# Moving three quarters of a product from the heads stage to the scores stage of a graph network kernel

**Profile.** How to read it: one execution, slowest core, us unless ns; L and a number is a source line. 1 busy time by engine, 2 the same in 40 slices (tenths; PEclk the granted TensorE clock), 3 DMA queues, 4 the chain that set the end, 5 groups by cost and what they waited for, 6 DMA issues and landing times. The chain is left out here.

```text
span 3875.8 us, 62219 instructions
## 1 busy us (share of the span) xinstructions
PE 3222.7 (83%) x14977; PEld 2411.6 (62%) x14977; DVE 2615.4 (67%) x6050; ACT 1295.7 (33%) x2956; POOL 2121.7 (55%) x2523
## 2 busy tenths in 40 slices
PE   6999999939999799999677996999500669985998
PEld 4888888826666577777424885788400137751776
DVE  5333333339999599999814997888412768853898
ACT  0111111118999466666442111222100112221232
POOL 1111111166665499998644774766585557755332
PEclk9999999969999899999888998999755889998999
DMA  3333333355554344444386775788300789988898
GB/s 115 118 116 117 114 118 117 113 164 153 162 164 148 122 144 141 141 144 144 134 271 232 217 218 160 238 259 259 110 6 5 275 267 309 310 280 304 281 296 261
DMA packets 391493, 702.12 MB, mean 181 GB/s; under 512 B 100282, under 2 KB 102889, under 8 KB 391274
## 3 DMA queue, kind: packets, MB, share of 16 engines
q1 hardware_dynamic: 325114, 509.29, 40.2%
q0 software_dynamic: 66288, 191.78, 16.5%
HBM read 406.03 MB, written 294.76 MB: 181 GB/s over the span
## 5 line engine op out<-in xcount | busy, mean ns | idle before, releaser
L436 DVE TENSOR_TENSOR sort_res<-sort_p_out,sort_bias 128x512 f32<-128x512 f32 x158 | 109.3, 692 | 390.0 <-PE sort_p_out L242 390.0
L242 PE MATMUL sort_p_out<-sort_w_hi,sort_xT_hi 128*128 128x512 f32 x948 | 370.9, 391 | 0.0
L242 PE MATMUL sort_p_out<-sort_w_lo,sort_xT_hi 128*128 128x512 f32 x948 | 370.8, 391 | 0.0
L539 POOL CAST sort_pos_i<-sort_rank 125x1 int32 (+1 forms) x80 | 17.0, 212 | 570.3 <-DVE sort_rank L425 513.5
L242 PE MATMUL sort_p_out<-sort_w_hi,sort_xT_lo 128*128 128x512 f32 x948 | 271.6, 408 | 0.0
L242 PEld LDWEIGHTS sort_p_out<-sort_w_lo,sort_xT_hi 128*128 128x128 f32 x948 | 178.3, 188 | 40.4
L242 PEld LDWEIGHTS sort_p_out<-sort_w_hi,sort_xT_hi 128*128 128x128 f32 x948 | 177.9, 188 | 39.6
L511 ACT COPY sort_res<-sort_p_out 128x512 f32<-128x512 f32 x79 | 46.4, 587 | 414.9 <-PE sort_p_out L242 414.9
L242 PEld LDWEIGHTS sort_p_out<-sort_w_hi,sort_xT_lo 128*128 128x128 f32 x948 | 166.5, 189 | 26.4
L2073 POOL DMA_INDIRECT scores_part<-uv,scores_idx x158 | 151.0, 956 | 36.8 <-DVE scores_raw L2098 14.5
L918 DVE COPY sums_res<-sums_p_sum 128x512 f32<-128x512 f32 x158 | 107.6, 690 | 92.9 <-DMA sums<-sums_res 68.6
(11 more groups left out here) (451 smaller groups left out, 10572.3 us busy)
## 6 DMA issues: line engine op xcount, KB each, us to landing
sums<-sums_res SPq DMA_DIRECT2D x237, 256.0 KB, 4.7
from_src<-sort_res SPq DMA_DIRECT2D x79, 256.0 KB, 2.0
from_dst<-sort_res SPq DMA_DIRECT2D x79, 256.0 KB, 2.6
from_x<-sort_res SPq DMA_DIRECT2D x79, 256.0 KB, 2.0
sums<-messages_res SPq DMA_DIRECT2D x79, 256.0 KB, 2.0
update_fx<-from_x SPq DMA_DIRECT2D x79, 256.0 KB, 2.6
x<-update_res SPq DMA_DIRECT2D x79, 256.0 KB, 4.2
conv_xt<-x SPq DMA_DIRECT2D x79, 256.0 KB, 3.0
```

The costliest lines, as they stand in the source:

```text
L242: ins = nc.tensor.matmul(out, x_half[:, i, :], w_half[:, j, :], start=n == 0, stop=n == len(products) - 1)
L436: nc.vector.tensor_tensor(res[n][s % 2][:, :], p_out[n][:, :], bias[n][:, :], ALU.add)\
```

**Timings so far.**

- time, median of 3: 3877.61 us (3877.43 to 3882.96)
- the profiled execution: 3877.47 us, its span 3875.8 us
- busy share PE, DVE, ACT, POOL: 83%, 67%, 33%, 55%
- heads stage, first product's matmul to last evacuation: 2433.2 to 2758.9 us
- scores stage, first gather to last gather's start: 2763.6 to 2973.9 us
- scores stage, last copy of the softmax's weights: 3018.4 us
- heads stage, VectorE's sums of the layer norm (L1019, L1022), of a tile: 0.68 and 0.18 us
- heads stage, VectorE's evacuation (L1949), of a tile: 0.68 us
- TensorE's granted clock, mean of the span: 0.926

**Reference program.**

```python
outs = []
for h in range(8):                                   # Ws: 8 x 512 x 64
    Wx = x @ Ws[h] + Wb[h]
    s = Wx[v_tgt] @ a_w[h, :d] + Wx[v_src] @ a_w[h, d:] + a_b[h]
    s = leaky_relu(s, negative_slope=0.2)
    alpha = _segment_softmax(s, v_tgt, n)            # over the edges of one target
    outs.append(segment_sum(alpha[:, None] * Wx[v_src], v_tgt, num_segments=n))
return stack(outs, axis=1).reshape(n, -1)
x3 = layernorm(x2 + attention(x2))
```

**Modification.** In the heads stage the product by Ws is done only for tiles 0, 4, 8 and so on (20 of 79). The 512x16 product is done for all of them, now from an unsplit float32 copy `xf` that ScalarE makes, by an unsplit matrix `wa`. The other 59 tiles are multiplied in the scores stage, which loads x2 again. There GpSimd reads the gather's indices where they lie and gathers into one large tile, all 158 in a row, without copies of indices between them. For the first 44 tiles VectorE makes the remainder `xT_lo` and evacuates the product; for the last 15 GpSimd makes it, behind its gathers, a matmul adds the bias, and ScalarE evacuates, while VectorE runs the softmax. TensorE and ScalarE do their steps of the softmax between those products (`next(softmax)`). The body of the stage is straight-line code.

```diff
+def add_halves(nc, out, x, s, w, start):
+    products = [(x.lo[s], w.hi[0], k) for k in range(KC)]
+    products += [(x.hi[s], half, k) for k in range(KC) for half in (w.lo[0], w.hi[0])]
+    for n, (x_half, w_half, k) in enumerate(products):
+        ins = nc.tensor.matmul(out, x_half[:, k, :], w_half[:, k, :], start=start and n == 0, stop=n == len(products) - 1)
+    return ins
...
 def head_products(nc, c, x1, y, g2, b2, stats2, head_weights, x2, wx, uv):
...
-                over_tiles(sp, NT, 4, (0, load), (4, store_x), (7, store))
+                over_tiles(sp, NT, 4, (0, load), (4, store_x), (6, store_uv), (7, store_out))
...
                 def rest(t, s):
-                    wait(dve, xT.hi_made, t + 1)
-                    wait(dve, product, t - 1)
-                    rest_of_blocks(nc, xT.lo[s % 2][:, :, :], p_turn[s % 2], xT.hi[s % 2][:, :, :]).then_inc(xT.made, 1)
+                    if s == 0:
+                        wait(dve, xT.hi_made, t + 4)
+                        wait(dve, product, t)
+                        rest_of_blocks(nc, xT.lo[0][:, :, :], p_turn[0], xT.hi[0][:, :, :]).then_inc(xT.made, 4)
...
+                def evacuate_uv(t, s):
+                    wait(dve, uv_product, t + 1)
+                    wait(dve, uv_stored[s % 2], landed(t, s % 2, 2) - 16)
+                    nc.vector.tensor_tensor(out_uv[s % 2][:, :], p_uv[s % 2][:, 0:2 * HEADS], bias_uv[:, :], ALU.add)\
+                        .then_inc(uv_made, 1)
...
-                over_tiles(dve, NT, 4, (1, norm_sums), (0, scale_y), (2, norm_scale), (5, evacuate), (3, rest))
+                over_tiles(dve, NT, 4, (1, norm_sums), (0, scale_y), (2, norm_scale), (4, evacuate_uv), (5, evacuate),
+                           (3, rest))
...
+                def multiply_uv(t, s):
+                    wait(pe, xf_made, t + 1)
+                    wait(pe, uv_made, t - 1)
+                    for k in range(KC):
+                        ins = nc.tensor.matmul(p_uv[s % 2][:, 0:2 * HEADS], xf[s % 2][:, k, :], wa[:, k, :],
+                                               start=k == 0, stop=k == KC - 1)
+                    ins.then_inc(uv_product, 1)
...
 def edge_softmax(...):
...
+        tiles = [t for t in range(NT) if t % 4]
+        BY_DVE = 44
...
+            def _(pe):
+                for w, _ in turned_weights:
+                    w.turn(pe)
+                softmax = softmax_on_pe(pe)
+                next(softmax)
+                for n in range(len(tiles) + 1):
+                    if n < len(tiles):
+                        pe.wait_ge(x_in[n % 4], 16 * (n // 4 + 1))
+                        wait_rest(pe, n - 2)
+                        wait(pe, xf_made, n - 1 - BY_DVE)
+                        turn_blocks(nc, c, p_turn[n % 2], xt[n % 4]).then_inc(x_turned, 1)
+                    if n > 0:
+                        m = n - 1
+                        wait_rest(pe, m)
+                        wait_out(pe, m - 2)
+                        if m >= BY_DVE:
+                            nc.tensor.matmul(p_out[m % 2][:, :], pick[:, :], bias_rows[:, :], start=True, stop=False)
+                        add_halves(nc, p_out[m % 2][:, :], xT, m % 2, w_halves, m < BY_DVE).then_inc(product, 1)
+                        if m > BY_DVE:
+                            next(softmax, None)
...
+            def _(pool):
+                for t in range(NET):
+                    for n, lst in enumerate(("src_list", "dst_list")):
+                        nc.gpsimd.indirect_dma_start(out=part[n][:, t, :], in_=uv[:, :], out_offset=None,
+                                                     in_offset=bass.IndirectOffsetOnAxis(ap=c[lst][:, t:t + 1], axis=0))\
+                            .then_inc(gathered[n], 16)
+                pool.wait_ge(xT.made, BY_DVE)
+                for n in range(BY_DVE, len(tiles)):
+                    pool.wait_ge(xf_made, n - BY_DVE + 1)
+                    pool.wait_ge(product, n - 1)
+                    nc.gpsimd.tensor_tensor(xT.lo[n % 2][:, :, :], xf[n % 2][:, :, :], xT.hi[n % 2][:, :, :],
+                                            ALU.subtract).then_inc(late_rest, 1)
...
             def _(dve):
...
+                for n in range(BY_DVE + 1):
+                    if n < BY_DVE:
+                        dve.wait_ge(xT.hi_made, n + 1)
+                        wait(dve, product, n - 1)
+                        rest_of_blocks(nc, xT.lo[n % 2][:, :, :], p_turn[n % 2], xT.hi[n % 2][:, :, :])\
+                            .then_inc(xT.made, 1)
+                    if n > 0:
+                        m = n - 1
+                        dve.wait_ge(product, m + 1)
+                        wait(dve, out_stored[m % 4], 16 * (m // 4))
+                        V.tensor_tensor(out[m % 4][:, :], p_out[m % 2][:, :], bias[:, :], ALU.add).then_inc(out_made, 1)
+
+                for n in range(2):
+                    dve.wait_ge(gathered[n], 16 * NET)
```

More of the change, by code:

```diff
@@ L1289, in use @@
         self.part = st.slots(st.sb, "part", 2, [P, D])
-        self.ab, self.wa = st.sb("ab", [P, HEADS]), st.sb("wa", [P, KC, 2 * HEADS])
-        self.part_made, self.reduced, self.wa_hi_made = (st.sem(n) for n in ("part_made", "reduced", "wa_hi_made"))
+        self.ab = st.sb("ab", [P, HEADS])
+        self.part_made, self.reduced = st.sem("part_made"), st.sem("reduced")
     def load(self, sp, Ws, Wb, a_w, a_b):
@@ L1874, in store_x, with store_uv, store_out @@
                     wait(sp, norm.made, t + 1)
[L1875 to L1880, removed]
-                over_tiles(sp, NT, 4, (0, load), (4, store_x), (7, store))
-                for n in range(3):
+                    sp.dma_start(rows(x2, t), res[s % 2][:, :]).then_inc(x_stored[s % 2], 16)
+                def store_uv(t, s):
+                    wait(sp, uv_made, t + 1)
+                    sp.dma_start(rows(uv, t), out_uv[s % 2][:, :]).then_inc(uv_stored[s % 2], 16)
+                def store_out(t, s):
+                    if s == 0:
+                        wait(sp, out_made, t + 4)
+                        sp.dma_start(rows(wx, t), out[:, :]).then_inc(out_stored, 16)
+                over_tiles(sp, NT, 4, (0, load), (4, store_x), (6, store_uv), (7, store_out))
+                for stored in (x_stored, uv_stored):
                     for s in range(2):
-                        sp.wait_ge(stored[n][s], 16 * len(range(s, NT, 2)))
+                        sp.wait_ge(stored[s], 16 * len(range(s, NT, 2)))
+                sp.wait_ge(out_stored, 16 * len(range(0, NT, 4)))
             @block.gpsimd
@@ L1939, in norm_scale @@
                     wait(dve, turned, t - 1)
-                    wait(dve, stored[0][s % 2], landed(t, s % 2, 2) - 16)
+                    wait(dve, x_stored[s % 2], landed(t, s % 2, 2) - 16)
                     norm.scale(dve, res[s % 2][:, :], yt[s][:, :], t, s % 2)
-                def evacuate(t, s):
[L1944 to L1952, removed]
-                over_tiles(dve, NT, 4, (1, norm_sums), (0, scale_y), (2, norm_scale), (5, evacuate), (3, rest))
+                def evacuate_uv(t, s):
[3 more added lines that the diff above has]
+                        .then_inc(uv_made, 1)
+                def evacuate(t, s):
+                    if s == 0:
+                        wait(dve, product, t + 4)
+                        wait(dve, out_stored, 4 * t)
+                        nc.vector.tensor_tensor(out[:, :], p_out[:, :], bias[:, :], ALU.add).then_inc(out_made, 4)
+                over_tiles(dve, NT, 4, (1, norm_sums), (0, scale_y), (2, norm_scale), (4, evacuate_uv), (5, evacuate),
+                           (3, rest))
             @block.scalar
@@ L1964, in copy_turned @@
                     wait(act, turned, t + 1)
-                    wait(act, product, t - 1)
-                    copy_blocks(nc, xT.hi[s % 2][:, :, :], p_turn[s % 2]).then_inc(xT.hi_made, 1)
+                    wait(act, uv_product, t - 1)
+                    nc.scalar.copy(xf[s % 2][:, :, :], p_turn[s % 2][:, :].rearrange("p (k m) -> p k m", k=KC))\
+                        .then_inc(xf_made, 1)
+                    if s == 0:
+                        wait(act, product, t)
+                        copy_blocks(nc, xT.hi[0][:, :, :], p_turn[0]).then_inc(xT.hi_made, 4)
                 over_tiles(act, NT, 4, (1, lambda t, s: norm.root(act, t, s % 2)), (3, copy_turned))
@@ L1981, in turn @@
                     wait(pe, norm.made, t + 1)
-                    wait(pe, xT.made, t - 1)
+                    wait(pe, xf_made, t - 1)
+                    if s == 2:
+                        wait(pe, xT.made, t + 2)
                     turn_blocks(nc, c, p_turn[s % 2], res[s % 2]).then_inc(turned, 1)
-                def multiply(t, s):
[L1986 to L1995, removed]
+                def multiply_uv(t, s):
[5 more added lines that the diff above has]
+                    ins.then_inc(uv_product, 1)
+                def multiply(t, s):
+                    if s == 0:
```

(156 more changed lines are left out.)

57 lines of the change are left out of this document (21 added, 36 removed).

**Forecast.** A GpSimd-VectorE loop was to bind the heads stage (58 us less), gathers and late tiles the scores stage (11 us more): 3877.6 - 58 + 11, about 3830 us; predicted 3828 us, 3795 to 3858.

**Outcome.** The edit hardly moved the run time (-0.23%).

The changed kernel takes 3868.6 us, the median of 16 runs (3864.89 to 3878.93), against 3877.62 us (3872.21 to 3887.82) for the kernel before beside it: a ratio of 0.9977, with a 95% interval of 0.9969 to 0.9984. It is faster by 9 us (0.23%) where about 50 were forecast, and lies above the forecast range of 3795 to 3858 us. The profiled execution has a span of 3867.4 us, against 3875.8 us before.

The account below looks back on a forecast made before the run.

Parts of the forecast that it names:

- 3.35 us a tile: Heads stage: forecast time of a tile, down from 4.08 us; over 79 tiles, 58 us less.
- The loop of two engines: Heads stage: GpSimd's add, VectorE's sums and next scaling of y bind next, about 3.2 us a tile with waits.
- 2.1 us less work a tile for TensorE: Heads stage: with the product done for one tile in four, TensorE's work falls by about 2.1 us a tile.
- That the clock could fall: Scores stage, in the slower case: products stall on late gathers and run at half clock (0.50) until 290 us.
- Loads come later: Heads stage: loads come later against the shorter loop; with a longer fourth tile, about 3.2 us becomes 3.35 us.
- 158 gathers: Scores stage: gathers with nothing between them start 1.27 us apart, so 158 need 201 us, unhidden.
- the 0.3 us gap: Scores stage: if the gap between gathers goes in straight-line code, another 35 us come off.
- The 44 tiles: Scores stage: turning weights (about 28 us) and 44 tiles of product at about 3.25 us end at 171 us.
- 11 us longer: Scores stage: it ends near 267 us against about 256 us before, 11 us more.
- the last fifteen tiles: Scores stage: they need GpSimd, free at about 205 us; at 3.5 us each, beside softmax, they end near 262.
- The copies of indices: Scores stage: only the two copies of indices go from the gather chain, 0.15 us a gather.
- The way to a slower kernel that the forecast named: Heads near 3.9 us a tile from queued loads, scores products stalled at half clock: about 3897 us; slower had chance 0.05.

**Why the forecast had the direction right and the size wrong.**

The kernel is 9 us faster (ratio 0.9977, interval 0.9969 to 0.9984) because the heads stage became 21.6 us shorter and the scores stage 15.5 us longer. The direction was right by that thin margin. The forecast gave the heads stage 3.35 us a tile and 58 us less, and that is the step that failed: it took 3.88 us a tile (4.09 before). The main cause of the small gain is there. With three quarters of the product gone, three things held the stage: a collision of VectorE and GpSimd (17.5 us when it alone was taken away), TensorE's lower clock (7.5 us when that alone was) and the place of x1's loads in their queue (15.9 us with the other two gone).

**The loop of two engines was seen, but its size was taken from instructions that ran apart.** The forecast had the next limit right: GpSimd's add, then VectorE's sums and its scaling of the next y, then the add again. It summed these to about 3.2 us with the scaling at 0.70 us, and took 3.35 us. In the changed kernel GpSimd shifts x1 (1.28 us) at the very time at which VectorE scales y, and the scaling took 1.115 us on average: it ends 0.54 us after the shift, so it waits for it. Before the change 12 of 56 scalings began during the shift, after it 46 of 59; that it was VectorE's remainder and evacuation that had kept the two apart is read from this and was not tried by itself. With the scale row read from PSUM and nothing else changed, the scaling took 0.66 us beside the shift and the kernel 3851.1 us, 17.5 us less. The Trainium skill's page "SBUF — State Buffer" (section "Who interferes with whom") has the rule: a VectorE instruction with two inputs in SBUF contends with a GpSimd instruction that reads SBUF, whoever issues first goes through and the other blocks, and with at most one SBUF input, outside the modes that use both ports, it does not contend. The traces agree: 1.28 us behind the shift, 0.66 us with one input in PSUM, and a shift of 1.72 instead of 1.29 us where the scaling was first by 0.06 us. Having only one tensor input in SBUF was not enough, though: the layer norm's scaling has just one, takes 0.54 us alone, and was held up here all the same, ending 0.28 us after the shift. Once the first collision was gone its mean went from 585 to 736 ns, and to 830 ns with TensorE kept busy too. Which mode it ran in, no trace shows.

**The clock was left out of the heads stage.** The forecast counted 2.1 us less work a tile for TensorE and took its product for free. TensorE's granted clock in the stage fell from 1.00 to 0.68, product matmuls started 0.43 us apart and not 0.23 (the 1.2 GHz level for the 2.4 GHz one), and the small product queued behind them kept VectorE waiting for 30 us in 290. Six useless matmuls in three of four tiles, and nothing else changed, brought the clock to 0.97 and that wait from 24.5 to 2.5 us in 230, and the kernel took 3861.05 us, 7.5 us less in spite of the added work. That the clock could fall is said in the forecast, but of the scores stage alone.

**"Loads come later" was named and allowed 0.15 us, together with the fourth tile.** With the scale row in PSUM and the useless matmuls together the kernel took 3834.6 us, a tile still 3.46 us, and GpSimd waited 47.6 us in 230 for loads of x1. With these loads in addition issued ahead of the stores of x2, uv and wx, that wait was 8.6 us, a tile took 3.18 us and the kernel 3818.7 us. So the 3.2 us of the loop is what the sum of its parts says, once the collision, the clock and the queue are out of the way. The three edits together are worth 49.9 us; what the order of the loads would give by itself in the changed kernel is not shown.

**The scores stage was forecast well.** 158 gathers were to take 201 us, since two in a row start 1.27 us apart; they took 198.7 us from first to last start, with the 0.3 us gap between them still there in straight-line code. The 44 tiles were to end at 171 us, and ended at 174 us. The stage was to be 11 us longer and is 15.5 us longer. The term that was short is the last fifteen tiles, at 3.5 us each: their evacuations are 4.3 us apart (2949.1 to 3009.2 us, fourteen steps), with TensorE busy for 63 of the 69 us. Two side terms were off without bearing on the sum. The copies of indices were put at 0.15 us a gather, but from first to last start the gathers took 210.3 us before and 198.7 us after, 0.07 us a gather. And 35 us were set on the chance that the 0.3 us gap would go, which it did not; 158 such gaps would be 47 us. What makes the stage longer is, as forecast, that those tiles wait for GpSimd, which issues gathers until 2941 us while TensorE stands still for 27 us, and then share TensorE with the softmax. With 52 tiles ahead of the softmax instead of 44, the kernel took 3840.67 us, 27.9 us less, and the stage was 9 us shorter than in the kernel before. How much of that is the filled wait, and how much that fewer tiles run beside the softmax (44.0 us long instead of 59.4), was not separated.

**The way to a slower kernel that the forecast named** (3897 us: heads at 3.9 us a tile, held up by loads, and a stalled, slow scores stage) had the heads stage's tile nearly right, 3.88 us, but with one reason out of three, so in part by luck; the scores stage did not stall that long, and ran at a clock of 0.95 once its late tiles came.

What stays open: about 2 us of the difference in span lie outside both stages and were not traced. The part from the `segment_sums` stage's first product by the weights to the end, with the same code in the changed kernel and in all its variants, took 845.4 to 856.3 us in their profiled executions (850.3 in the changed kernel), so a kernel's gain can differ by some 5 us from that of the stage. Kernels with the edits of both stages at once were not run, so that their gains add is not shown.

**What to carry to other kernels.**

When a bottleneck is taken away, the loop behind it does not run at the durations that its instructions have in the old trace: they may have been kept apart by the work that is going. Before summing, ask for each pair of VectorE and GpSimd instructions that will now overlap whether they can block each other (here two kinds of VectorE instructions did, one with two SBUF inputs and one with a single SBUF tensor), and count in the new trace how often they meet; ask also whether TensorE stays busy enough to hold its clock, and what the DMA queue issues ahead of the next load. Where work is split between an early and a late part by a constant (44 of 59 tiles), look for the engine on which the late part depends and put the split where that engine comes free.

**What the runs showed of the hardware.**

- VectorE's 128x512 multiplication of two SBUF operands takes 0.66 us alone and ends about 0.54 us after a GpSimd addition that began before it (44 of 46 cases in the changed kernel; in the other two both began within 0.01 us, and GpSimd's addition took the delay, 1.77 and 1.79 us). The same instruction with one operand in PSUM takes 0.66 us beside that addition. Where VectorE was first, GpSimd's addition took 1.72 us instead of 1.29.
- VectorE's 128x512 scaling by two columns (TENSOR_SCALAR, its one tensor input in SBUF) takes 0.54 us alone and ends about 0.28 us after a GpSimd addition that it meets, and so took up to 1.5 us. Taking away the first collision made this one frequent: a mean of 736 ns for 585.
- Matmuls whose result nobody reads made a kernel 7.5 us faster, with a granted clock of 0.97 instead of 0.67 in the stretch.
- With the loads of x1 issued ahead of three stores in the same queue, and not behind them, GpSimd's wait for them fell from 47.6 to 8.6 us in 230 at the same DMA share (0.83 and 0.84), and the kernel took 15.9 us less.
- Indirect DMAs issued back to back by GpSimd start 1.25 to 1.27 us apart (0.94 us busy and 0.3 us between), both in a loop with waits and in straight-line code, and 1.25 us apart while VectorE stood idle (2916 to 2940 us).
